# Second-layer products in banks of their own, the values' bias laid by ScalarE, and the third-order Chebyshev weights multiplied first

### What does this kernel compute?

```python
# layer 0, Chebyshev, 4 orders
d = jnp.sum(graph, axis=-1) ** (-0.5)
L = eye[None] - d[:, :, None] * graph * d[:, None, :]
polys = [eye, L]; then twice: polys.append(2.0 * jnp.matmul(L, polys[-1]) - polys[-2])
prop = jnp.einsum('kbnm,bmc->kbnc', mul_L, inputs)
out = jnp.einsum('kbnc,kcd->bnd', prop, weight[:, 0]) + bias
# layer 1: encoder, two attention layers (H = 128), an MLP
h1 = jnp.tanh(x @ enc_w + enc_b)
v = jnp.tanh(h @ wv + bv); q = jnp.tanh(h @ wq + bq); k = jnp.tanh(h @ wk + bk)
scores = jnp.einsum('bnd,bmd->bnm', q, k)
att = jax.nn.softmax(scores * mask - NEG * (1.0 - mask), axis=2)
h_next = jnp.einsum('bnm,bmd->bnd', att, v)
# layer 2: graph convolution with adj + I, layer 3: adj @ h, compared with 0.5
```

### What was edited?

Queries and keys of attention layer 2 go to turn_ps[1] and score_ps[1] (before: all to qkv_ps). ScalarE writes the values' bias into the bank (lay_bias), and the values products add to it; the picking product and the making of its rows are gone. The weights step multiplies all four orders, so its rows are 256 wide; u3 is its third-order part times d, made by VectorE, and split by GpSimd as before. After the propagate of the third order the result is turned, as for the other orders, and its two halves are added. All tables are new; HEAD, TAIL and the other engines' ORDER are left out here.

```diff
-TAIL_ROUNDS = 5
-LAST_AGE = 4
+TAIL_ROUNDS = 4
+LAST_AGE = 2
...
 ORDER = {
     "tensor": """
-        scores0.2-2 turn_a0-0 turn_a1-0 scores1.2-2 queries.1-1 scores2.2-2 turn_a2-0 turn0.2-2
-        turn_a3-0 scores3.2-2 keys.1-1 turn1.2-2 cheb_ht-0 last_prop-3 values.1-1 cheb_weights-0
-        last_fold-3 turn2.2-2 scores0.1-1 cheb_prop3-0 turn3.2-2 scores1.1-1 cheb_fold3-0
-        spread_inv.2-2 attend.2-2 cheb_prop2-0 scores2.1-1 turn0.1-1 cheb_fold2-0 mlp1-2
-        turn1.1-1 scores3.1-1 mlp2-2 cheb_prop1-0 mlp3-2 turn2.1-1 turn3.1-1 cheb_fold1-0
-        spread_inv.1-1 attend.1-1 gcn_prop-2 queries.2-1 gcn_fold-2 enc_ht-0 keys.2-1 encode-0
-        values.2-1""".split(),
+        turn1.1-2 turn2.1-2 cheb_fold1-1 turn3.1-2 spread_inv.1-2 attend.1-2 gcn_prop-3 enc_ht-1
+        queries.2-2 keys.2-2 encode-1 gcn_fold-3 values.2-2 turn_a0-0 turn_a1-0 queries.1-1
+        scores0.2-2 turn_a2-0 turn_a3-0 scores1.2-2 keys.1-1 cheb_ht-0 scores2.2-2 last_prop-3
+        scores3.2-2 cheb_weights-0 turn0.2-2 last_fold-3 scores0.1-1 turn1.2-2 turn2.2-2
+        cheb_prop3-0 turn3.2-2 scores1.1-1 cheb_fold3-0 spread_inv.2-2 attend.2-2 cheb_prop2-0
+        scores2.1-1 values.1-1 cheb_fold2-0 mlp1-2 scores3.1-1 turn0.1-1 mlp2-2 cheb_prop1-0
+        mlp3-2""".split(),
     "scalar": """
...
     "gpsimd": """
-        norm_last-4 add_mlp_bias-3 roots-1 cheb_u3-1 split_qk.1-2 mask_bias-2 more_roots-1
-        cheb_f0-1 norm_gcn-3 add_cheb_bias-0 norm_enc-1 split_qk.2-2 norm_cheb-0""".split(),
+        norm_gcn-3 norm_enc-1 norm_cheb-0 split_qk.2-2 norm_last-3 add_cheb_bias-0 roots-0
+        split_qk.1-1 cheb_u3-0 more_roots-0 add_mlp_bias-1 mask_bias-1 cheb_f0-0""".split(),
 }
...
-        cheb_hi = sb("cheb_hi", [P, K - 1, C], F32R)
-        cheb_lo = sb("cheb_lo", [P, K - 1, C], F32R)
+        cheb_hi = sb("cheb_hi", [P, K, C], F32R)
+        cheb_lo = sb("cheb_lo", [P, K, C], F32R)
...
         def cheb_part(k):
-            return pre_ps[:, :, 0:RB // 2 * (K - 1) * C]\
-                .rearrange("p a (i k c) -> p a i k c", k=K - 1, c=C)[:, :, :, k, :]
+            return pre_ps[:].rearrange("p a (i k c) -> p a i k c", k=K, c=C)[:, :, :, k, :]
...
+        def qkv_bank(a, k):
+            return (turn_ps[1] if k == 2 else score_ps[1] if k == 1 else qkv_ps) if a else qkv_ps
...
             def cheb_u3(g):
-                pool.wait_ge(root_done, g.n + 1)
-                pool.wait_ge(h_ready["pre"], 2 * g.n + 1)
-                pool_pre.add(gp.tensor_tensor(u3[:], h_nat["pre"][:, :, 0, :],
-                                              over_blocks(dinv[g.keep][:, 0:RB]), ALU.mult))
-                pool.wait_ge(pool_pre.sem, pool_pre.so_far())
+                pool.wait_ge(u3_made, g.n + 1)
                 if follows(g):
                     pool.wait_ge(y_ready["pre"], 3 * g.n)
...
+            def lay_bias(g, a, after):
+                act.wait_ge(qkv_done, after)
+                sc.activation(qkv_ps[:].rearrange("p (i h) -> p i h", h=H),
+                              bv_f[a][:].unsqueeze(1).to_broadcast([P, RB, H]), ACT.Copy)\
+                    .then_inc(bias_laid, 1)
             def take(g, a, k, whole, high, bias):
                 for n, to in enumerate((high[a], whole)):
                     if n and follows(g, a):
                         act.wait_ge(qkv_split, 4 * g.n + 2 * a + k - 1)
-                    sc.activation(to[:], qkv_ps[:], ACT.Tanh, **bias).then_inc(qkv_done, 1)
+                    sc.activation(to[:], qkv_bank(a, 2 - k)[:], ACT.Tanh, **bias).then_inc(qkv_done, 1)
             def queries(g, a):
                 if first(g) and a == 0:
             def keys(g, a):
                 act.wait_ge(qk_ready, 4 * g.n + 2 * a + 2)
                 take(g, a, 1, k_t, k_hi, {"bias": kq_bs[a][1][:]})
+                if a == 0:
+                    lay_bias(g, 0, 10 * g.n + 4)
             def values(g, a):
                 act.wait_ge(v_ready, 2 * g.n + a + 1)
                 sc.activation(v_n[a][:], qkv_ps[:], ACT.Tanh).then_inc(qkv_done, 1)
+                if a == 0:
+                    lay_bias(g, 1, 10 * g.n + 5)
             def exponent(i):
                 def f(g, a):
...
                 d = by_bank(over_blocks(d_half[:]))
                 dve.wait_ge(cheb_ready, g.n + 1)
                 dve.wait_ge(half_done, g.n + 1)
+                ve.tensor_tensor(by_bank(u3[:]), cheb_part(3), by_bank(over_blocks(dinv[g.keep][:, 0:RB])),
+                                 ALU.mult).then_inc(u3_made, 1)
                 ve.tensor_tensor(by_bank(e2[:]), cheb_part(2), d, ALU.mult).then_inc(cheb_taken, 1)
...
-                dve_pre.add(ve.tensor_tensor(e2[:], rows(pre_ps[:, 1, :]), e2[:], ALU.add))
+                dve_pre.add(ve.tensor_tensor(e2[:], half(pre_ps[:, 1, :], 0), e2[:], ALU.add))
+                dve.wait_ge(dve_pre.sem, dve_pre.so_far())
+                dve_pre.add(ve.tensor_tensor(e2[:], half(pre_ps[:, 1, :], 1), e2[:], ALU.add))
                 dve.wait_ge(dve_pre.sem, dve_pre.so_far())
                 ve.tensor_tensor(c[:], e2[:], over_blocks(d_m2[:]), ALU.mult).then_inc(c_ready, 1)
...
                 for i in range(RB):
-                    w = (K - 1) * C
+                    w = K * C
                     for part in (cheb_hi, cheb_lo):
                         mm = te.matmul(pre_ps[:, i // 2, i % 2 * w:(i % 2 + 1) * w],
...
             def cheb_fold(k):
                 def f(g):
                     keep_busy(g, f"cheb_fold{K - k}")
-                    up = turn_up if k > 1 else partial(fold_up, by=cheb_ws[:, K - 1, :])
-                    up("pre", 3 * g.n + k, pre_ps[:, 1, :]).then_inc(prop_ready, 1)
+                    turn_up("pre", 3 * g.n + k, pre_ps[:, 1, :]).then_inc(prop_ready, 1)
                 return f
...
                     pe.wait_ge(h1_done, g.n + 1)
                 else:
                     pe.wait_ge(attended, 2 * g.n + 1)
-                if follows(g, a):
-                    pe.wait_ge(qkv_done, 10 * g.n + 5 * a)
-                te.matmul(qkv_ps[:], att_ws[a][2][:], source(g, a)[:], start=True, stop=True)\
+                if follows(g) and a == 0:
+                    pe.wait_ge(qkv_done, 10 * g.n)
+                te.matmul(qkv_bank(a, 2)[:], att_ws[a][2][:], source(g, a)[:], start=True, stop=True)\
                     .then_inc(qk_ready, 1)
             def keys(g, a):
-                pe.wait_ge(qkv_done, 10 * g.n + 5 * a + 2)
-                te.matmul(qkv_ps[:], att_ws[a][1][:], source(g, a)[:], start=True, stop=True)\
+                pe.wait_ge(attended if a else qkv_done, 2 * g.n + 1 if a else 10 * g.n + 2)
+                te.matmul(qkv_bank(a, 1)[:], att_ws[a][1][:], source(g, a)[:], start=True, stop=True)\
                     .then_inc(qk_ready, 1)
             def values(g, a):
-                if first(g):
-                    pe.wait_ge(bias_rows, 3 + (a + 1) * (3 + 2 + RB - 1))
-                pe.wait_ge(qkv_done, 10 * g.n + 5 * a + 4)
-                te.matmul(qkv_ps[:], pick_bf[:, :],
-                          bv_rows[a][:].rearrange("p i h -> p (i h)"), start=True, stop=False,
-                          skip_group_check=True)
+                pe.wait_ge(bias_laid, 2 * g.n + a + 1)
+                if a:
+                    pe.wait_ge(attended, 2 * g.n + 1)
                 for i in range(RB):
                     mm = te.matmul(qkv_ps[:, i * P:(i + 1) * P],
                                    source(g, a)[:, i * P:(i + 1) * P], att_ws[a][0][:],
                 part = slice(i * P, (i + 1) * P)
                 if i == 0:
                     pe.wait_ge(qkv_done, 10 * g.n + 5 * a + 3)
+                if i == 1 and a:
+                    pe.wait_ge(qkv_done, 10 * g.n + 9)
                 te.matmul(score_ps[i % 2][:], q_hi[a][:, part], k_hi[a][:], start=True, stop=False)
                 if i == 0:
```

More of the change, by code:

```diff
@@ L15 @@
 from contextlib import ExitStack
-from functools import partial
 import numpy as np
@@ L50 @@
-        values.2-1""".split(),
-    "scalar": """
[L52 to L57, removed]
@@ L58 @@
-    "vector": """
[L59 to L63, removed]
+        turn1.1-2 turn2.1-2 cheb_fold1-1 turn3.1-2 spread_inv.1-2 attend.1-2 gcn_prop-3 enc_ht-1
@@ new lines @@
+        queries.2-2 keys.2-2 encode-1 gcn_fold-3 values.2-2 turn_a0-0 turn_a1-0 queries.1-1
[4 more added lines that the diff above has]
+        mlp3-2""".split(),
+    "scalar": """
+        copy_pt2.1-2 row_sum0-0 copy_pt3.1-2 row_sum1-0 row_sum2-0 copy_inv.1-2 enc_ht-1
+        gcn_copy-3 queries.2-2 encode-1 keys.2-2 values.2-2 copy_at0-0 copy_at1-0 queries.1-1
+        copy_at2-0 row_sum3-0 exp0.2-2 copy_at3-0 cheb_ht-0 keys.1-1 exp1.2-2 last_copy-3
+        exp2.2-2 copy_pt0.2-2 copy_pt1.2-2 exp3.2-2 copy_pt2.2-2 cheb_copy3-0 copy_pt3.2-2
+        cheb_copy2-0 copy_inv.2-2 exp0.1-1 mlp1-2 values.1-1 copy_pt0.1-1 mlp2-2 exp1.1-1
+        exp2.1-1 exp3.1-1 cheb_copy1-0 copy_pt1.1-1""".split(),
@@ L64 @@
+    "vector": """
```

(138 more changed lines are left out.)

### What does the profiler show before the change?

One profiled execution on the slowest core, in us unless ns is written; L12 is line 12 of the kernel. 1 busy time (PEld: TensorE's weight loads), 2 busy tenths in 40 slices (PEclk: granted clock), 3 DMA queues, 4 the chain that ended last, 5 costly groups with the idle time before them and its releaser, 6 DMA issues.

```text
span 784.7 us, 11493 instructions
## 1 busy us (share of the span) xinstructions
PE 726.3 (93%) x3675; PEld 514.7 (66%) x3711; DVE 594.1 (76%) x1706; ACT 428.7 (55%) x901; POOL 349.4 (45%) x476
## 2 busy tenths in 40 slices
PE   8788999999999999999999999999999999999886
PEld 4366767667675766757676766767676676766663
DVE  3576769787888878788887978878797877876443
ACT  3264747475555747565564846456474645546440
POOL 6152627272543716264462726346272625524301
PEclk9998999999999999999999999999999999999999
DMA  6100200303012030202102030201203020000000
...
DMA packets 37388, 30.17 MB, mean 38 GB/s; under 512 B 24016, under 2 KB 25552, under 8 KB 37328
## 3 DMA queue, kind: packets, MB, share of 16 engines
...
q10 hardware_dynamic: 992, 0.23, 0.1%
...
## 4 chain that ended last, share of the span: by engine, by line
PE 55%; DVE 31%; issue 6%; POOL 4%; ACT 2%; DMA 1%; POOLq 0%; SPq 0%; ACTq 0%; DVEq 0%
PE pre_ps L1160 10%; PE turn_ps L1317 6%; PE post_ps L1160 5%; PE qkv_ps L1250 4%; PE turn_ps L1283 4%; PE score_ps L1268 3%; DVE score_ps L967 3%; PE score_ps L1269 2%; DVE at_lo L875 2%; PE score_ps L1265 2%; DVE u_pair_post L889 2%; DVE x L1024 2%; DVE u_pair_post L887 2%; PE pre_ps L1148 2%; POOL rstd_pre L552 2%
## 5 line engine op out<-in xcount | busy, mean ns | idle before, releaser
L747 ACT ACTIVATE negz<-negz,negmax 128x512 f32<-128x512 f32 x128 | 92.4, 722 | 104.8 <-DVE negmax L975 104.7
L967 DVE TENSOR_TENSOR score_ps<-score_ps,a_nat 128x512 f32<-128x512 f32 x128 | 88.7, 693 | 35.2 <-PE score_ps L1269 34.7
L1317 PE MATMUL turn_ps<-pt,v_n 128*128 128x512 f32 x224 | 102.9, 602 | 4.2 <-ACT pt L754 4.2
L975 DVE CUSTOM_DVE_ANT_0 negz<-score_ps,gate 128x512 f32<-128x512 f32 x128 | 88.5, 692 | 5.0 <-POOL gate L627 0.6
L1160 PE MATMUL pre_ps<-at_hi,u_pair_pre 128*128 128x512 f32 x192 | 86.9, 453 | 2.0 <-DVE u_pair_pre L889 2.0
L552 POOL TENSOR_TENSOR rstd_post<-vareps_post,nhalf 128x4 f32<-128x4 f32 x32 | 32.7, 1023 | 114.0 <-DVE vareps_post L851 113.9
L754 ACT ACTIVATE pt<-turn_ps 128x512 f32<-128x512 f32 x128 | 74.4, 595 | 12.5 <-PE turn_ps L1283 12.5
L619 POOL TENSOR_TENSOR tmp<-e 128x256 f32<-128x256 f32 x16 | 13.5, 846 | 149.6 <-DVE c L935 149.6
L1160 PE MATMUL pre_ps<-at_lo,u_pair_pre 128*128 128x512 f32 x192 | 75.8, 395 | 0.0
L1283 PEld LDWEIGHTS turn_ps<-ident,negz 128*128 128x128 f32 x512 | 61.2, 142 | 21.6 <-issue 16.2
L1283 PE MATMUL turn_ps<-ident,negz 128*128 128x128 f32 x512 | 74.4, 273 | 0.5 <-DVE h_t L993 0.5
...
## 6 DMA issues: line engine op xcount, KB each, us to landing
...
inv_d<-inv_total SPq DMA_DIRECT2D x28, 2.0 KB, 2.2
...
```

Source lines behind the costliest of these rows:

```text
L747: sc.activation(probs[:, i, :], negz[:, i, :], ACT.Exp, bias=negmax[:, i:i + 1], scale=-1.0, accum_out=total[:, i:i + 1]).then_inc(probs_d ...
L967: ve.tensor_tensor(score_ps[i % 2][:], score_ps[i % 2][:], a_nat[s][:, i, :], ALU.mult)\
L975: ve.tensor_tensor_reduce(negz[:, i, :], score_ps[i % 2][:], gate[:, i, :], -1.0, 3.0e38, ALU.add, ALU.min, negmax[:, i:i + 1]).then_inc(b ...
L1317: mm = te.matmul(turn_ps[0][:], v_n[a][:, j * P:(j + 1) * P], pt[:, j, :], start=(j == 0), stop=(j == RB - 1))
```

### What were the times without the change?

| | |
|---|---|
| time, median of 3 | 786.78 us |
| the profiled execution | 786.54 us, span 784.7 us |
| granted TensorE clock | 0.995 |
| TensorE matmul busy | 726.3 us (93%) |
| TensorE weight load busy | 514.7 us (66%) |
| VectorE busy | 594.1 us (76%) |
| ScalarE busy | 428.7 us (55%) |
| GpSimd busy | 349.4 us (45%) |
| chain that ended last | PE 55%, DVE 31%, issue 6%, POOL 4%, ACT 2% |

### What happened to the run time?

Change in run time: -3.3%.

The changed kernel takes 759.1 us, the median of 5 runs (758.2 to 764.17), against 786.48 us before. The ratio is 0.9665, with a 95% interval of 0.9643 to 0.9688. That is 27.4 us less.

What follows compares the result with a forecast made beforehand. TensorE was taken to bound the steady part, busy 726.3 us of 784.7. From 786.8 us, less 7.4 (bias products), 6.4 (folds) and 8 (encoder wait), plus 2 (wider weights) and 3 (new waits), came 770 us, range 762 to 781.

Steps and rivals of the forecast that it cites:

- the 8 us for the encoder product's wait: On TensorE, second-layer queries and keys side by side fill about half of the 17.0 us wait for h_t's split: 8 us less.
- 3 us added for new waits: u3's new way through VectorE and two GpSimd steps, mostly covered by scores and turns, with bias copies on ScalarE: 3 us more.
- 32 picking passes: On TensorE, the bias products ahead of the values products are removed, 0.23 us each: 7.4 us less.
- 16 folds turned into a transpose: On TensorE, the third-order fold of eight passes, 1.00 us, becomes a turn of four, 0.60 us: 6.4 us less.
- the wider weights product: On TensorE, weights passes 256 columns wide instead of 192: 4.7 us in proportion, taken as 2 us more.
- The rival, 794 us: GpSimd's 1.19 us for u3 laid bare in every graph, 19 us, and the encoder wait stays; slower given 0.07.

### Why the prediction named too small a gain

The prediction was 770 us, with a range of 762 to 781. The time is 759.1 us, below the range. The direction and the reason for it, that TensorE sets the time, held. The term that failed is the 8 us for the encoder product's wait, the only gain in the sum that is not work taken off TensorE: the new order and the banks brought 16.0 us. A second term, 3 us added for new waits, guarded against something that hardly came (0.5 us).

**The main cause.** The 27.4 us come in two parts, and one run between the two kernels divides them. The new tables together with the banks of their own make 16.0 us: with these alone, and the bias product and the old third-order fold kept, the kernel took 770.5 us against 786.5. The work taken off TensorE makes the other 11.4 us, from 770.5 to 759.1.

**The work taken off: right.** The prediction took 0.23 us for each of 32 picking passes and 0.40 us for each of 16 folds turned into a transpose, and gave 2 us back for the wider weights product: 11.8 us. The passes of after, start to start, give 0.79 us per graph, 12.7 us; the time fell 11.4 us. Passes of 256 columns followed each other at 0.12 us against 0.11 us for 192, so the widening cost 1.1 us (0.07 us for 16 graphs), not the 4.7 us in proportion to the columns nor the 2 us taken.

**The wait of the encoder product: mis-sized.** The prediction said that queries and keys side by side would fill about half of the 17.0 us that the encoder product waits for the split of h_t, and took 8 us. In after the wait is 2.2 us, nearly all of it gone, and tables and banks together brought 16.0 us. I had asked only what TensorE could do in the meantime, and not why the split was late. It stood on VectorE behind the two steps of gcn_fold, which belong to the graph convolution of an older graph. The second of these took 1.30 us, beside a GpSimd split, where the same step takes 0.42 us with GpSimd at rest; had it taken 0.42 us, the split could have begun 0.88 us earlier, and TensorE waited 1.23 us there. By this estimate the collision with GpSimd, more than the place in the table, made the wait. The new table has the split first. With that pair alone exchanged in the old kernel the encoder wait fell from 17.0 to 4.2 us, with nothing more put in the gap. How much the queries and keys now side by side would have filled without it, no run shows. TensorE can't slip past such a wait: the Trainium skill, page "TensorE: Matmul & The Clock Gate", section "Step-by-step: what each phase is for", says that only weight loads are pulled ahead and matmuls keep program order. The trace agrees as far as it goes: in the 1.23 us that one encoder product waited no matmul ran.

**A wait behind the wait: not seen.** The exchange alone gave 3.3 us only (783.2 us), since the values product then waited 9.6 us for the tanh of the keys to leave the one bank. The banks then gave 6.7 us more (776.5 us), and the rest of the new tables 6.0 us (770.5 us). So the 16.0 us can't be read off one row of waits. The tables alone, in the old code, cost 28.7 us (815.2 us): with queries and keys side by side in one bank, keys and values waited 41.8 us for ScalarE. And after with the one bank put back took 832.8 us, with 47.4 us in these waits (now for the bias laid behind the keys too) and 26.9 us of longer busy time of nearly the same instructions, at a granted clock of 0.959 for 0.991. The prediction had it that the banks let queries and keys follow each other with no wait for ScalarE, which is so in the new kernel's list of waits; that the whole new order hangs on this was not in its sum.

**The new chains: guarded against and nearly free.** For u3's new way through VectorE and GpSimd, and for the bias laid by ScalarE, 3 us were added. TensorE waited 0.3 and 0.2 us for them in after. The rival, 794 us with u3's splitting bare, did not come, but the way it described exists: the code of after in the tables of before took 860.4 us. GpSimd's old table splits u3 ahead of queries and keys, GpSimd waited 112.4 us for u3, and the scores waited 55.0 us for k_lo, the low part of the keys. TensorE was also busy 33.3 us longer there than in after, at a granted clock of 0.948 for 0.991. In the new table that step stands behind the split of the queries and keys. That this place is what made it free is read from the trace; no run moved the step alone.

With the sizes measured the sum would have been 786.5 - 16.0 - 12.7 + 0.5 = 758.3 us.

What stays open: how the 6.0 us of the remaining new tables divide among their many moves, how the 0.9 us per graph that is neither work nor listed wait came about, and whether the shorter step alone would have done what the exchange did, which is only an estimate here.
